# Narrow attentions with three single score banks, four ring banks and exponentials of 512 columns

## The edit

The scores have three single banks in turn, numbered over all lanes of all steps, and each score waits for its own bank's exponential. The ring has four banks. The entry stands in the middle of the slot, between the two halves, on TensorE, ScalarE and VectorE. Each lane has its own exponential of up to 512 columns.

```diff
-    RING, RINGB, PRING, CTXB = 3, 4, 3, 7
+    RING, RINGB, SRING, PRING, CTXB = 4, 3, 3, 3, 7
     for m_now, s_now, x_now in slots:
-        ring += [("m", n, l) for n in m_now for l in LANE_ORDER]
+        ring += [("m", n, l) for n in m_now for l in LANE_ORDER[0:2]]
         if x_now is not None:
             ring.append(x_now)
+        ring += [("m", n, l) for n in m_now for l in LANE_ORDER[2:4]]
...
-        def pair(n, p):
-            return ps[:, 2 * p:2 * p + 2, :]
+        def score_bank(n, l):
+            return ps[:, (LANES * n + l) % SRING, :]
...
-                    if n >= 1:
-                        pe.wait_ge(exped.sem, exped.base + 2 * n + p - 1)
...
+                            if x == 0 and LANES * n + l >= SRING:
+                                pe.wait_ge(exped.sem, exped.base + LANES * n + l - SRING + 1)
...
                     for n in behind[0:1]:
                         apply(n, 0)
+                    if x_now is not None:
+                        feed(x_now)
                     for n in s_now[0:1]:
                         score(n, 1)
...
-                    if x_now is not None:
-                        feed(x_now)
...
-                    nc.scalar.activation(pr[:, n % PRING, p, :, 0:m], pair(n, p)[:, :, 0:m], ACT.Exp,
-                                         scale=undo).then_inc(exped.sem, 1)
+                    for l in (2 * p, 2 * p + 1):
+                        nc.scalar.activation(pr[:, n % PRING, p, l % 2, 0:m], score_bank(n, l)[:, 0:m], ACT.Exp,
+                                             scale=undo).then_inc(exped.sem, 1)
...
-                    for n in s_now:
+                    for n in s_now[0:1]:
+                        exp(n, 0)
+                    if x_now is not None and by_act(x_now):
+                        take(x_now)
+                    for n in s_now[0:1]:
+                        exp(n, 1)
+                    for n in s_now[1:]:
                         exp(n, 0)
                         exp(n, 1)
-                    if x_now is not None and by_act(x_now):
-                        take(x_now)
...
-                    if s and slots[s - 1][2] is not None and not by_act(slots[s - 1][2]):
-                        take(slots[s - 1][2])
                     for n in m_now:
-                        take_maxima(n, LANE_ORDER)
+                        take_maxima(n, LANE_ORDER[0:2])
+                    if x_now is not None and not by_act(x_now):
+                        take(x_now)
+                    for n in m_now:
+                        take_maxima(n, LANE_ORDER[2:4])
```

More of the change, by code:

```diff
@@ L636, in score @@
                     u, j, c, t, q0, m = s_piece(n)
-                    out, b = pair(n, p), j % 2
-                    if n >= 1:
-                        pe.wait_ge(exped.sem, exped.base + 2 * n + p - 1)
+                    b, out = j % 2, [score_bank(n, l) for l in (2 * p, 2 * p + 1)]
                     if t == 0 and p == 0:
@@ L646, in score @@
                         for i, l in enumerate((2 * p, 2 * p + 1)):
-                            mm = nc.tensor.matmul(out[:, i, 0:m], kt[rows(l), b, keys], qt[rows(l), b, queries],
+                            if x == 0 and LANES * n + l >= SRING:
+                                pe.wait_ge(exped.sem, exped.base + LANES * n + l - SRING + 1)
+                            mm = nc.tensor.matmul(out[i][:, 0:m], kt[rows(l), b, keys], qt[rows(l), b, queries],
                                                   start=(x == 0), stop=(not masked and x == len(operands) - 1),
@@ L651, in score @@
                         for i in range(2):
-                            mm = nc.tensor.matmul(out[:, i, 0:P], w["identb"][:, :], w["mask_kq"][:, :], start=False,
+                            mm = nc.tensor.matmul(out[i][:, 0:P], w["identb"][:, :], w["mask_kq"][:, :], start=False,
                                                   stop=True)
@@ L692, in apply @@
                     if half == 0:
-                        pe.wait_ge(exped.sem, exped.base + 2 * (n + 1))
+                        pe.wait_ge(exped.sem, exped.base + LANES * (n + 1))
                         if t == 0 and u >= 1:
@@ L925, in narrow_attention @@
     scored.passed(2 * len(s_steps))
-    exped.passed(2 * len(s_steps))
+    exped.passed(LANES * len(s_steps))
     applied.passed(len(s_steps))
```

## The computation

```python
scores = jnp.einsum('bhqd,bhkd->bhqk', q, k) * d ** (-0.5)     # first; d = 8
scores = jnp.where(_mask(s)[None, None], -jnp.inf, scores)      # all keys behind the query
attn = jax.nn.softmax(scores, axis=-1)
ctx = jnp.einsum('bhqk,bkhd->bqhd', attn, v)
...
scores = jnp.einsum('bhid,bhjd->bhij', Q, K) / scale            # second
QJ = jnp.einsum('bhid,hde->bhie', jnp.tanh(Q), J_attn)
delta = jnp.einsum('bhie,bhje->bhij', QJ, jnp.tanh(K))
scores = scores + lambda_attn * delta
probs = jax.nn.softmax(jnp.where(causal, -jnp.inf, scores), axis=-1)
```

## Baseline

| what | value |
|---|---|
| median of 3 runs (lowest to highest) | 3659.22 us (3647.75 to 3662.94) |
| the profiled execution: time, span | 3640.34 us, 3638.5 us |
| mean granted TensorE clock | 0.831 |
| PE, DVE, ACT, POOL busy, whole span | 92%, 66%, 57%, 41% |
| first attention, 300 to 360 us: PE, DVE, ACT busy; clock | 57.52, 43.22, 41.96 us of 60; 0.99 |
| second attention, 1260 to 1320 us: PE, DVE, ACT busy; clock | 58.08, 36.37, 41.36 us of 60; 1.00 |

### Profiler output for the unedited kernel

How to read it: one execution, slowest core, us unless ns; L and a number is a source line. 1 busy time by engine, 2 the same in 40 slices (tenths; PEclk the granted TensorE clock), 3 DMA queues, 4 the chain that set the end, 5 groups by cost and what they waited for, 6 DMA issues and landing times. The chain is left out here.

```text
span 3638.5 us, 47666 instructions
## 1 busy us (share of the span) xinstructions
PE 3342.3 (92%) x18432; PEld 1156.8 (32%) x18432; DVE 2416.7 (66%) x3623; ACT 2071.8 (57%) x2719; POOL 1479.5 (41%) x1018
## 2 busy tenths in 40 slices
PE   6999999899999998788888787999999999999997
PEld 3333333433333334111111153333333333333324
DVE  3677782357656724799999955766666666666635
ACT  2457565334654653799999842545554555545553
POOL 2544410121212000000000002888888888888891
PEclk7789887878988888555555586999999999999998
DMA  2000000000000000221111001000000001000000
GB/s 96 24 24 24 13 1 1 1 1 1 1 1 1 2 1 35 20 20 14 18 15 14 6 1 29 15 15 15 15 15 15 15 15 30 15 15 15 15 1 12
DMA packets 52515, 53.68 MB, mean 15 GB/s; under 512 B 41473, under 2 KB 42625, under 8 KB 51778
## 3 DMA queue, kind: packets, MB, share of 16 engines
q1 hardware_dynamic: 49698, 41.18, 6.0%
q0 software_dynamic: 2592, 9.44, 0.8%
HBM read 25.44 MB, written 4.19 MB: 8 GB/s over the span
## 5 line engine op out<-in xcount | busy, mean ns | idle before, releaser
L1747 POOL TENSOR_TENSOR wi_acc<-wi_acc,wi_pr 128x1024 f32<-128x1024 f32 x448 | 1053.3, 2351 | 148.6 <-ACT wi_pr L1941 100.9
L844 DVE TENSOR_REDUCE na_pmax<-ps 128x1 f32<-128x512 f32 (+3 forms) x1280 | 706.4, 604 | 337.2 <-PE ps L665 173.4
L1941 ACT ACTIVATE wi_pr<-ps,d_undo 128x1024 f32<-128x1024 f32 x512 | 561.9, 1112 | 591.1 <-PE ps L1777 556.9
L1996 DVE TENSOR_REDUCE wi_pmax<-ps 128x1 f32<-128x512 f32 x1024 | 658.9, 686 | 352.6 <-PE ps L1819 345.3
L802 ACT ACTIVATE na_pr<-ps,n_undo 128x1024 f32<-128x1024 f32 (+3 forms) x640 | 617.0, 985 | 376.3 <-PE ps L647 204.7
L1205 PE MATMUL ps<-di_qs,di_ks 72*128 72x512 bf16 x1024 | 528.8, 620 | 84.6 <-ACT ps L1233 28.2
L1216 DVE TENSOR_REDUCE di_m_head<-ps 128x1 f32<-128x1024 f32 x512 | 580.6, 1212 | 14.1 <-PE ps L1205 14.1
L1233 ACT ACTIVATE ps<-ps,di_m_head 128x1024 f32<-128x1024 f32 x512 | 557.1, 1091 | 21.6 <-DVE di_m_head L1216 21.5
L1791 PE MATMUL ps<-wi_pr,wi_v 128*64 128x512 f32 x2048 | 494.5, 604 | 1.2 <-ACT wi_pr L1941 1.2
L701 PE MATMUL ps<-na_pr,na_vs 128*32 128x256 f32 (+1 forms) x4608 | 375.3, 412 | 9.5 <-ACT na_us L794 8.4
L1774 PE MATMUL ps<-wi_qq,wi_kk 128*128 128x512 f16 x1024 | 310.1, 385 | 6.6 <-ACT wi_pr L1941 5.7
(11 more groups left out here) (342 smaller groups left out, 3419.7 us busy)
## 6 DMA issues: line engine op xcount, KB each, us to landing
wi_qq<-wi_high SPq DMA_DIRECT2D x32, 256.0 KB, 4.3
bf_tu<-f_up POOLq DMA_DIRECT2D x9, 512.0 KB, 4.8
bf_td<-f_down POOLq DMA_DIRECT2D x9, 512.0 KB, 5.5
di_qs<-dq_parts SPq DMA_DIRECT2D x144, 32.0 KB
di_ks<-dk_parts SPq DMA_DIRECT2D x144, 32.0 KB
wi_kh<-wi_high SPq DMA_DIRECT2D x16, 256.0 KB, 3.1
wi_kk<-wi_high SPq DMA_DIRECT2D x16, 256.0 KB, 4.8
wi_kk<-wi_low SPq DMA_DIRECT2D x16, 256.0 KB, 4.6
```

The costliest lines, as they stand in the source:

```text
L844: nc.vector.tensor_reduce(pmax[:, u % 2, l, tile - CH * c, kc:kc + 1], bank(("m", n, l))[:, 0:m], AX.X, ALU.max).then_inc(took_v.sem, 1)
L1747: nc.gpsimd.tensor_tensor(part, so_far, pr[:, n % RING, :], ALU.add).then_inc(summed.sem, 2 if t == 1 else 1)
L1941: nc.scalar.activation(pr[:, n % RING, :], ps[:, slot(n):slot(n) + 2, :].rearrange("p a b -> p (a b)"), ACT.Exp, scale=w["d_undo"][:, inde ...
L1996: nc.vector.tensor_reduce(pmax[:, 2 * j + n:2 * j + n + 1], bank(e + n), AX.X, ALU.max).then_inc(took_v.sem, 1)
```

## Measured

Change in run time: +2.9%.

The changed kernel takes 3760.99 us (median of 4 runs, 3749.36 to 3765.14), the kernel before, beside it, 3653.48 us (3634.66 to 3662.94): 107 us more, a ratio of 1.0287 with a 95% interval of 1.0244 to 1.0331. The profiled executions differ by 119 us (spans 3757.9 and 3638.5 us).

What follows compares the result with a forecast made beforehand. The prediction took VectorE's maxima to bound the first narrow attention and TensorE the second. It added 67 us of loss less 40 us of returned waits, 27 us, to 3659 us: 3686 us, 8 in 10 between 3625 and 3750.

Steps and rivals of the forecast that it cites:

- slower as the likeliest outcome: Whole kernel: slower by over 0.5% had chance 0.55, within 0.5% 0.23, faster by over 0.5% 0.22.
- 67 us lost to the exponentials and the wait: Both narrow attentions: 480 half steps without an entry to hide the loss, 0.14 us each.
- The fourth ring bank and the entry half a step after the last maximum: Both narrow attentions: of about 88 us of TensorE's waits on banks VectorE still reads, 40 us come back.
- ScalarE's longer exponentials: First narrow attention: ScalarE needs 1.36 us a half step against 1.24 us for VectorE's maxima, 0.12 us more.
- the 1.36 us of two exponentials added up: ScalarE, each lane pair: two exponentials of 512 columns, 0.68 us each, replace one of 1024 columns at 1.11 us.
- up to 160 were forecast: ScalarE, both narrow attentions: split exponentials over 640 pairs add up to 160 us of its work.
- The loop of score and exponential: Second narrow attention: three banks for four lanes keep a half step from going under 1.47 us, 0.15 us more.
- the 0.1 us put down for the signal: Second narrow attention: estimated signal time in the loop, beside 0.69 us from score to exponential and 0.68 us of exponential.
- The sum: Both attentions, serial: 67 us lost less 40 us given back leaves 27 us, nearly all on the path; 3686 us.
- The other side: Both narrow attentions: VectorE stalls cause most uneven pace; 60 of 88 us return, 20 us lost, about 3619 us.

## Review

### Why the prediction was wrong

Forecast were 3686 us, from 3625 to 3750, which is 27 us more than the kernel before, with slower as the likeliest outcome; measured were 3760.99 us, 107 us more. The direction was right, the size was not.

The main cause of the measured outcome is the wait that three score banks bring. A score may not start before the exponential three lanes back is through, so lane 3 waits for lane 0 of its own step and lane 1 of the next step for lane 2. With four real banks, the entry last and three ring banks, this wait alone took the kernel from 3667.59 to 3765.73 us: 98 us. With three real banks it was 102 us. The scores that start right behind the exponential they wait for (within 0.12 us) rose from 129 to 386 of some 1270, 332 of them on lanes 1 and 3.

Taken apart, with one run for each step in this order, the change is:

| step | us | difference |
|---|---|---|
| kernel before | 3654.43 | |
| exponentials of 512 columns | 3667.59 | +13 |
| three score banks instead of four | 3769.86 | +102 |
| four ring banks instead of three | 3732.10 | -38 |
| entry in the middle | 3760.99 | +29 |

The prediction had 67 us lost to the exponentials and the wait, and 40 us given back by the fourth ring bank and the entry's place. Measured were 115 us lost and 9 us given back. Its steps, in terms of half steps (the work of one pair of lanes, from its first score matmul to the next pair's):

- *The fourth ring bank and the entry half a step after the last maximum give back 40 us of TensorE's waits on VectorE.* Mis-sized. The bank alone gave the forecast amount, 38 us (3769.86 to 3732.10 us), but the entry in the middle, counted here as part of the gain, costs 29 us with three score banks and 30 us with four. In the profiled executions with four score banks the entry in the middle made the first attention 34 us longer, where the clock fell from 0.82 to 0.77, and the second 15 us (these executions lie 44 us apart, the medians 30). That the place costs is shown; how it brings the lower clock is not.
- *ScalarE's longer exponentials cost 0.12 us a half step in the first attention.* Wrong as a price. A pair of 512 columns takes 1.26 us (median of 448 pairs) and not the 1.36 us of two exponentials added up, as the record of the second starts 0.10 us before that of the first ends. Splitting them adds 86 us of ScalarE's busy time in the two attentions, where up to 160 were forecast, and 13 us of time: ScalarE had idle time between its instructions, as long as TensorE could write one pair ahead.
- *The loop of score and exponential makes a half step at least 1.47 us in the second attention, 0.15 us more.* The mechanism was right, the bound was too long. The rows of the changed kernel have half steps of 1.38 and 1.39 us: 0.64 us from lane 0's score to its exponential, 0.69 us of exponential, and 0.05 us until lane 3's score starts. No run shows the 0.1 us put down for the signal; scores held by an exponential start 0.05 to 0.06 us behind it. At the full clock, the same half steps with four and with three score banks, the entry last and three ring banks, grew by 0.12 us on average in the second attention (median from 1.32 to 1.39 us) and by 0.06 us in the first (24 us over 199 and 12 us over 217).
- *The sum: 480 half steps without an entry, 0.14 us each, are 67 us, less the 40 us leaves 27 us.* This is the step that failed. The count is not the reason: 521 half steps have no entry in the traces with the entry last. The sum prices all of them at the length they have at the full clock, and has no term for the clock that went down with the waits. Between four and three score banks, the half steps that kept the full clock took 36 us more; another 68 us lie in 79 half steps that had it with four banks and lost it with three (22 others gained it, 13 us less). In the second attention the granted clock went from 0.84 to 0.78. Half steps without an entry take 1.34 us there at the full clock and 2.00 us at the lower one (means, with three banks). The second failure is the 40 us above, of which the entry's place took 29.
- *The other side: stalls on VectorE are the cause of the uneven pace, and the kernel gets faster, 3619 us.* Wrong. The stalls did go, over both attentions from 118.2 to 59.1 us. But 27 us of that went when a score bank was taken away and the kernel took 102 us longer, so they were no gain; 22 us went with the fourth ring bank, which gave 38 us of time.

The Trainium skill, "TensorE: Matmul & The Clock Gate", section "A second HAM failure mode: psum-queue depth-cycling", tells of a kernel that cycles through PSUM banks and whose TensorE idles shortly between groups of matmuls often enough for the clock to swing between its two levels. The traces here agree: with one score bank less and the same work, the granted clock of the second attention fell from 0.84 to 0.78.

### What to carry to other kernels

With fewer buffers than the stages of one step, producer and consumer are tied within the step; read the loop from the waits, and test it by putting the wait of the smaller ring on the larger one before a bank is given away. A bank moved from one wait to another is a trade: here it gave 38 us at the ring and took 102 us at the scores. A wait that shrinks is not yet time gained, as the engine that waited may only have become slower elsewhere. When a change makes TensorE wait, price the work at both clock levels, with the share of each from the stage's own row: here 79 half steps that lost the full clock took 68 us more.

### What the runs showed of the hardware that was not expected

- With three score banks, waits of 0.71, 0.47 and 0.71 us ahead of weight loads, one behind the other, stood ahead of a fall of the clock, and the 24 matmuls behind it took 2.79 instead of 1.50 us. With four banks waits of 0.47 and 0.49 us stood at the same place, and the clock did not fall. Over the two attentions, one score bank less brought the mean clock from 0.82 and 0.84 to 0.80 and 0.78 with the same matmuls.
- 640 added matmuls of 512 columns raised the mean clock of the whole program from at most 0.814 to at least 0.835 and still cost 30 us (11 to 65 us in three executions). What the higher clock gave back was not isolated.
- An exponential of 512 columns takes 0.68 us and one of 1024 columns 1.11 us, so an instruction has a fixed part of about 0.25 us (twice 0.68 less 1.11). Behind another of its pair it is about 0.15 us (1.26 less 1.11). The Trainium skill, "VectorE: DVE Perf Modes", section "The TRN2 errata", has a fixed 172 cycles at 1.2 GHz for ScalarE from PSUM to SBUF, by estimate 0.14 us; a single exponential shows more in the trace here, and the trace decides.
